# Two transformer layers on one core: attention ordered by token halves, with the maxima's rows of all groups sent into QA by DMA

### What is the reference?

```python
x = x + ln(attn0(ln(x)));  x = x + ln(moe0(ln(x)))
x = x + ln(attn1(ln(x)));  x = x + ln(moe1(ln(x)))
# attention, T = 1024, 16 heads of 16
scores = einsum('bhtd,bhsd->bhts', q, k) * scale         # float32 accuracy
y = softmax(scores + causal) @ v ;  y @ Wo + bo
# experts
top_vals, top_idx = top_k(router(x), 4)
out = sum over the four of gate * (silu(x Wg) * (x Wu)) Wd  +  shared expert
```

### What was edited?

The groups are now (token half, head group): all four head groups of the first half, then all four of the second, in 48 steps of the same size as before. Projection, rotation, splitting and copies go by half; one copy holds 8 heads of 512 tokens in place of 4 heads of 1,024. A list orders the work of all engines from the norm ahead of attention to the shared expert. The second half's projection stands between the first maxima, the first half's output projection, norms, router and top-4 between steps 32 and 44, and those of the second half after the steps, mixed with the shared expert. The rows of all eight groups go out on the SyncE queue (`SUMMED_ROWS` is empty; the selector matmul on `sel` runs for no group). The sums after the experts are read and normed by halves.

```diff
-    out = [(0, b) for b in range(TPC)]
-    for b in range(TPC):
-        out += [(1, b), (1, TPC + b)]
+GROUPS = [(c, g) for c in range(NC) for g in range(NG)]
+BLOCKS = (tuple(range(TPC)), tuple(b for x in range(TPC) for b in (x, TPC + x)))
+STEPS = [(n, b) for n, (c, _) in enumerate(GROUPS) for b in BLOCKS[c]]
+SUMMED_ROWS = ()
+BEYOND = 2
+LEAD = 3
+MIDDLE = {32: ("yt0", "yt1"), 33: ("oproj0",), 34: ("oproj1",), 36: ("stA",), 37: ("nA",), 38: ("stB",),
+          40: ("xnorm",), 41: ("ft0", "ft1"), 43: ("router",), 44: ("topk",)}
+def schedule(L):
+    out, rest = front(L)          # front, back: lists of the work ahead of and behind the steps
...
+    for n in range(NGR):
+        stream += units[n][BEYOND if n else 0:]
+        nxt = units[n + 1][:BEYOND] if n + 1 < NGR else []
+        stream += nxt + [("rows", n)]
+        need.append(len(stream))
...
+    points = [(0, need[0])] + [(FIRST[n] - LEAD, need[n]) for n in range(TPC, NGR)]
...
+    for st in range(NSTEP + 2):
+        more = stream[at:max(at, reach(st))]
...
+        out += [middle(0, x) for x in MIDDLE.get(st, ())]
+    out.append(("turn", NGR - 1))
+    return out + [middle(1, x) if isinstance(x, str) else x for x in back(L)]
...
+        def max_rows(eng, L, n):
+            c, g = GROUPS[n]
             for j in range(NSH):
                 eng.dma_start(QA[KQ + j:KQ + j + 1, HG * g:HG * (g + 1), c * CH:(c + 1) * CH],
-                              mT[HG * j:HG * (j + 1), c * CH:(c + 1) * CH]).then_inc(S(f"max_rows{L}_{c}"), 16)
+                              mT[HG * j:HG * (j + 1), n % 2, :]).then_inc(S(f"max_rows{L}_{n % 2}"), 16)
...
+                def copies(c, m):
+                    t = slice(c * CH, (c + 1) * CH)
+                    for part in range(PARTS):
+                        for j, (dst, those) in enumerate(((QA, Q_PARTS), (KA, K_PARTS))):
...
+                            for r in range(NPROD):
+                                if those[r] == part:
+                                    sp.dma_start(dst[DH * r:DH * (r + 1), HM * m:HM * (m + 1), t], parts[:, m, j, part, :])\
+                                      .then_inc(S(f"qa_rows{L}_{m}"), 16)
-                                        sp.dma_start(dst[DH * r:DH * (r + 1), HG * g:HG * (g + 1), :],
-                                                     part_of(m, j, part)[GP * e:GP * (e + 1), :])\
-                                          .then_inc(S(f"qa_rows{L}_{g}"), 16)
...
+                def rows_out(n):
+                    if n not in SUMMED_ROWS:
+                        sp.wait_ge(S(f"act_out{L}"), OUT_NO[L][("rows", n)])
+                        max_rows(sp, L, n)
+                copies(0, 0)
+                copies(0, 1)
+                for n in range(TPC - 1):
+                    rows_out(n)
+                copies(1, 0)
+                copies(1, 1)
+                rows_out(TPC - 1)
...
+                for n in range(TPC, NGR):
+                    rows_out(n)
...
+                sp.wait_ge(S("added_0"), 16 * (E0[L] + TILES[L]) // 2)
+                sums(0, 0)
+                sp.wait_ge(S("added_1"), 16 * (E0[L] + TILES[L]) // 2)
+                sums(1, 0)
+                sums(0, 1)
+                sums(1, 1)
```

More of the change, by code:

```diff
@@ new lines, in back @@
+def back(L):
+    if L == 0:
+        return ["yt0", "yt1", "oproj0", "oproj1", ("up", 0), "stA", ("up", 1), "nA", ("silu", 0), "stB", ("mult", 0),
+                ("silu", 1), "xnorm", ("mult", 1), "ft0", "ft1", "router", "topk", ("gates",),
+                ("counts",), ("ranks",), ("up", 2), ("begins",), ("up", 3), ("slots",), ("silu", 2), ("silu", 3),
+                ("mult", 2), ("mult", 3)] + [("down", i) for i in range(NT)]
+    out = ["yt0", "yt1", "oproj0", "oproj1", ("up", 0), ("up", 1), "stA", "nA", ("silu", 0), ("silu", 1), "stB",
+           ("mult", 0), ("mult", 1), ("up", 2), "xnorm", ("silu", 2), ("up", 3), "ft0", "ft1", "router", ("mult", 2),
+           "topk", ("silu", 3), ("gates",), ("mult", 3), ("up", 4), ("ranks",), ("up", 5), ("slots",)]
+    for u in range(4, 2 * (SFULL[1] + 1)):
+        if u >= 6:
+            out.append(("up", u))
+        out += [("silu", u), ("mult", u)]
+        if u >= 7 and u - 7 < TPC:
+            out.append(("down", u - 7))
+    return out + [("down", i) for i in range(TPC, NT)]
@@ new lines, in schedule, with reach @@
+def schedule(L):
+    out, rest = front(L)
+    stream, need, cost = [], [], []
+    units = [[("max", n, u) for u in range(len(MAX_UNITS[c]))] for n, (c, _) in enumerate(GROUPS)]
+    for n in range(NGR):
[3 more added lines that the diff above has]
+        need.append(len(stream))
+    for x in stream:
+        cost.append((cost[-1] if cost else 0) + (MAX_UNITS[GROUPS[x[1]][0]][x[2]][5] + 128 if x[0] == "max" else 0))
+    points = [(0, need[0])] + [(FIRST[n] - LEAD, need[n]) for n in range(TPC, NGR)]
+    def reach(st):
+        if st >= points[-1][0]:
+            return len(stream)
+        (s0, a), (s1, b) = next((x, y) for x, y in zip(points, points[1:]) if x[0] <= st < y[0])
+        to = cost[a - 1] + (cost[b - 1] - cost[a - 1]) * (st + 1 - s0) / (s1 - s0)
+        return max(a, sum(x <= to for x in cost))
+    at = 0
+    out += rest[:2]
+    rest = rest[2:]
+    while at < need[0]:
+        out.append(stream[at])
+        at += 1
+        if rest:
+            out.append(rest.pop(0))
+    out += rest
+    for st in range(NSTEP + 2):
+        more = stream[at:max(at, reach(st))]
+        at += len(more)
+        n = STEPS[st][0] if st < NSTEP else NGR
+        if n and st == FIRST[n] + 3:
+            more.append(("turn", n - 1))
@@ L149, in schedule @@
         out += more
[L150 to L166, removed]
@@ new lines, in schedule, with empties @@
+    out.append(("turn", NGR - 1))
+    return out + [middle(1, x) if isinstance(x, str) else x for x in back(L)]
+SCHEDULE = [schedule(L) for L in range(2)]
+EMPTIES = {"max": "dve", "rows": "act", "turn": "dve", "proj": "act", "vpair": "act", "oproj": "act", "router": "dve",
+           "counts": "dve", "ranks": "dve", "begins": "dve"}
+def empties(L, x):
+    if x[0] in ("xt", "yt", "ft"):
+        return ("act", "dve")[x[2]]
+    return ("act", "dve")[L] if x[0] == "down" else EMPTIES.get(x[0])
@@ new lines, with number @@
+UNITS = [[x for x in SCHEDULE[L] if empties(L, x)] for L in range(2)]
+UNIT_NO = [{x: n for n, x in enumerate(UNITS[L])} for L in range(2)]
+OUT_NO = [{x: sum(empties(L, y) == empties(L, x) for y in UNITS[L][:n + 1]) for n, x in enumerate(UNITS[L])}
+          for L in range(2)]
+def number(kind, keep=lambda L, x: True):
+    return [{x: n for n, x in enumerate(y for y in SCHEDULE[L] if y[0] == kind and keep(L, y))} for L in range(2)]
+PROJ_NO, PART_NO, ROPE_NO = number("proj"), number("part"), number("rope")
@@ new lines, in taker @@
+def taker(x):
+    return "dve" if x[1] == 0 and x[2] == 0 else "pool"
+TAKEN_NO = {who: number("part", lambda L, x, who=who: taker(x) == who) for who in ("dve", "pool")}
+NPART = {who: [len(TAKEN_NO[who][L]) for L in range(2)] for who in TAKEN_NO}
+SCALES = [("ln", "stA", "stB"), ("sumA", "sumS", "sumB", "stA", "stB")]
+SCALE_ITEMS = [(L, x) for L in range(2) for x in SCHEDULE[L] if x[0] in SCALES[L]]
+SCALED = {x: n + 1 for n, x in enumerate(SCALE_ITEMS)}
+NORM_TILES = [{"norm": TPC // 2, "nA": TPC, "xnorm": TPC // 2}, {"norm": TPC // 2, "sumN": TPC, "nA": TPC, "xnorm": TPC}]
@@ L191 @@
+NORM_ITEMS = [(L, x) for L in range(2) for x in SCHEDULE[L] if x[0] in NORM_TILES[L]]
+NORMED = {x: sum(NORM_TILES[L][y[0]] for L, y in NORM_ITEMS[:n]) for n, x in enumerate(NORM_ITEMS)}
+HALF_ITEMS = [(L, x) for L, x in NORM_ITEMS if NORM_TILES[L][x[0]] < TPC]
+NORMED_DVE = {x: TPC // 2 * (n + 1) for n, x in enumerate(HALF_ITEMS)}
+SCALED_ALL, NORMED_ALL = len(SCALE_ITEMS), sum(NORM_TILES[L][x[0]] for L, x in NORM_ITEMS)
 class Chain:
@@ L434, in _ @@
[L434 to L452, removed]
-                    if L == 0 and g >= 1:
-                        for i in range(g - 1, sum(TILES) // 8, NG - 1):
-                            empty_slots(*((0, 8 * i) if 8 * i < TILES[0] else (1, 8 * i - TILES[0])))
@@ L457, in _ @@
+                for m in range(KD):
+                    for j in range(2):
+                        sp.wait_ge(*left(L, 1, m, 1, j))
+                expert_constants(L)
+                for n in range(TPC, NGR):
+                    rows_out(n)
+                    for i in range(n - TPC, TILES[L] // 8, TPC):
+                        empty_slots(L, 8 * i)
+                zero_sums(L)
                 if L == 0:
-                    zero_sums(0)
-                    zero_sums(1)
+                    sp.dma_start(cos_t[:, :], a["cos"]).then_inc(S("rope"), 16)
+                    sp.dma_start(sin_t[:, :], a["sin"]).then_inc(S("rope"), 16)
+                    attention_weights(1)
@@ L772, in _, with router @@
-                pe.wait_ge(S(f"w_shared{L}"), 48)
-                srest, erest = SHARED[L] - SFULL[L] * P, INTER[L] - P
```

(263 more changed lines are left out.)

898 lines of the change are left out of this document (418 added, 480 removed).

### What did one profiled run look like?

One profiled execution on the slowest core, in us unless ns is written; L12 is line 12 of the kernel. 1 busy time (PEld: TensorE's weight loads), 2 busy tenths in 40 slices (PEclk: granted clock), 3 DMA queues, 4 the chain that ended last, 5 costly groups with the idle time before them and its releaser, 6 DMA issues.

```text
span 970.9 us, 14673 instructions
## 1 busy us (share of the span) xinstructions
PE 743.7 (77%) x4353; PEld 431.0 (44%) x4353; DVE 483.4 (50%) x1442; ACT 331.3 (34%) x660; POOL 308.1 (32%) x369
## 2 busy tenths in 40 slices
PE   4957999984646898889890545899997499998960
PEld 2423344244215666666660332333424345766640
DVE  3358778126502444434444685878723842334434
ACT  3513566812112222222220332366673321122211
POOL 1401111200473455555552132111110047245550
PEclk9969999995777999999995775899999599999995
DMA  3895535800354999999995079702001111599964
GB/s 84 113 127 66 190 111 153 269 20 0 100 198 140 255 268 246 262 250 259 250 236 143 0 99 124 83 12 92 2 2 43 53 57 39 147 260 235 266 150 135
DMA packets 90107, 134.43 MB, mean 138 GB/s; under 512 B 11355, under 2 KB 68554, under 8 KB 89936
## 3 DMA queue, kind: packets, MB, share of 16 engines
q1 hardware_dynamic: 59280, 101.44, 40.2%
q0 software_dynamic: 16896, 19.37, 11.6%
q10 hardware_dynamic: 13888, 13.06, 5.0%
HBM read 80.74 MB, written 40.06 MB: 124 GB/s over the span
## 4 chain that ended last, share of the span: by engine, by line
PE 36%; POOL 17%; issue 17%; DVE 13%; DMA 10%; ACT 4%; SPq 1%; POOLq 0%; ACTq 0%; DVEq 0%
POOL acc L597 13%; PE ps L722 6%; PE ps L706 6%; DVE mx L1163 5%; PE ps L677 5%; PE ps L783 5%; DMA QA<-mT 4%; PE ps L643 3%; DMA acc<-X,token 3%; POOL slot_rows L585 3%; PE ps L817 2%; PE ps L624 2%; DMA KA<-X 2%; POOL pause L595 2%; ACT X L951 2%
## 5 line engine op out<-in xcount | busy, mean ns | idle before, releaser
L1163 DVE TENSOR_REDUCE mx<-ps 128x1 f32<-128x512 f32 (+3 forms) x304 | 180.9, 656 | 73.2 <-PE ps L680 62.7
L951 ACT ACTIVATE X<-ps 128x1024 f32<-128x1024 f32 (+1 forms) x192 | 146.6, 810 | 109.6 <-PE ps L706 109.1
L597 POOL DMA_INDIRECT acc<-X,token x96 | 149.8, 1561 | 15.1 <-issue 14.9
L840 PE MATMUL ps<-X,KA 128*128 128x128 f32 x1152 | 150.4, 282 | 2.4 <-DMA KA<-in_ex 2.0
L840 PEld LDWEIGHTS ps<-X,KA 128*128 128x128 f32 x1152 | 139.8, 196 | 6.3 <-issue 4.1
L677 PE MATMUL ps<-KA,QA 112*128 112x512 bf16 (+3 forms) x384 | 117.0, 357 | 17.6 <-DMA KA<-X 13.5
L574 POOL TENSOR_SCALAR_AFFINE_SELECT X<-X 128x512 f32<-128x512 f32 x64 | 40.8, 637 | 259.8 <-ACT X L951 259.8
L1366 DVE TENSOR_SCALAR X<-ps,egate 128x256 f32<-128x256 f32 x96 | 46.5, 484 | 147.8 <-DMA acc<-X,token 142.7
L706 PE MATMUL ps<-QA,KA 114*128 114x512 bf16 (+3 forms) x384 | 96.0, 337 | 24.5 <-DMA QA<-mT 20.9
L1019 ACT ACTIVATE X<-ps 128x256 f32<-128x256 f32 x96 | 36.8, 384 | 218.9 <-PE ps L828 95.2
L585 POOL DMA_INDIRECT slot_rows<-xn,slot_i x64 | 64.8, 1013 | 123.2 <-issue 73.5
(11 more groups left out here) (185 smaller groups left out, 856.9 us busy)
## 6 DMA issues: line engine op xcount, KB each, us to landing
KA<-in_ex SPq DMA_DIRECT2D x96, 512.0 KB
slot_rows<-empty SPq DMA_DIRECT2D x12, 1060.0 KB, 9.9
X<-slot_rows ACTq DMA_DIRECT2D x96, 132.5 KB
KA<-in_dn SPq DMA_DIRECT2D x64, 64.0 KB
X<-acc SPq DMA_DIRECT2D x8, 512.0 KB, 4.9
QA<-X SPq DMA_DIRECT2D x28, 128.0 KB, 7.3
KA<-X SPq DMA_DIRECT2D x28, 128.0 KB, 8.6
QA<-w_sdn SPq DMA_DIRECT2D x28, 128.0 KB, 17.7
```

What stands on the lines that cost most here:

```text
L597: pool.indirect_dma_start(out=acc[L][r % 2], out_offset=bass.IndirectOffsetOnAxis(ap=token[:, r:r + 1], axis=0), in_=erows[:, r % 2, :], i ...
L840: mm = pe.matmul(ps[:, 2 + r % 2, m * P:(m + 1) * P], w_ex[:, r, col:col + P], rowsT[:, r % 2, k, :], start=(k == 0), stop=(k == KD - 1))
L951: nc.scalar.activation(probs[:, st % PB, 2 * p:2 * p + 2, off:CH], ps[:, 4 + 2 * p:6 + 2 * p, off:CH], ACT.Exp, scale=SCALE).then_inc(S(f" ...
L1163: v.tensor_reduce(mx[:, part, i, h0:h0 + nh], ps[:, n % RB, 0:nh * w].rearrange("p (h w) -> p h w", h=nh), AX.X, ALU.max)\
```

### What were the times without the change?

| | |
|---|---|
| time, median of 3 | 972.73 us (972.32 to 975.97) |
| profiled execution, its own time | 972.89 us |
| its span in the profile | 970.9 us |
| granted TensorE clock, mean | 0.893 |
| TensorE matmul busy | 743.7 us (77%) |
| VectorE / ScalarE / GpSimd busy | 483.4 / 331.3 / 308.1 us |

### What was expected?

Where the change acts, chains and copies were taken to bound the kernel, not steady TensorE work. Savings of 14 + 22 + 20 + 17 + 2 - 12 = 63 us gave 910 us, range 875 to 945.

### What happened to the run time?

The kernel now needs 2.9% more time.

The changed kernel takes 999.96 us (median of 10, 993.01 to 1007.76); the kernel before, on the same chips, 972.53 us (966.52 to 977.33). The ratio is 1.0286, 95% interval 1.0246 to 1.0326: 2.9% slower, where 910 us was forecast. The profiled execution took 1003.7 us, its span is 1001.8 us.

A forecast was written before the change was run, and what follows sets the result against it.

The forecast's parts named there:

- I take back 6 us a layer for TensorE waiting in mid-attention: Mid-attention, both layers: second half's copies queue behind the third group's rows, fourth group's rows behind them; 12 us lost in all.
- 14 us off the start in layer 0, 22 in layer 1: Before attention: only the first token half must be normed, projected, split and copied; saves 14 us and 22 us.
- TensorE full: Inside attention: TensorE is busy 73.73 of 79 us, so reordering that part buys nothing.
- 20 us off behind attention in layer 0 and 17 in layer 1: After attention: a chain over one half saves 20 of 50 us; layer 1, gaps filled with shared expert work, 17.
- queued behind copies of the other groups: Kernel before, first group: maxima's rows wait behind other groups' copies, taking 12.00 us (layer 0) and 12.56 us (layer 1).
- half-length pieces copied at half the rate: Strongest slow case: the 28 copies slow down, TensorE stands some 35 us per layer at reduced clock; about 985 us.
- The tail, taken by halves, gives 2: End of the kernel: taking the tail by halves saves 2 us.

### Why was the prediction wrong?

The main cause of the measured outcome is the place of the second half's copies on the queue. They are issued behind the third group's rows, so the maxima of the second half's first group wait for them: 14.9 us in layer 0 and 15.0 in layer 1, with 3.3 us in each for rows that are not there yet, and a granted clock of 0.75 over the stretch of 41 us around it in layer 0. With the rows of the first three groups left out of the scores, so that the copies follow one another without a pause and no work is added, the kernel takes 965.24 us, ratio to before 0.9948, against 999.96 us and 1.0286 for the changed kernel. That is 3.4%, some 33 us: more than the whole loss of 27 us.

That explains the loss, but not all of the miss. By the two traces, forecast and measurement lie 94 us apart (63 us less forecast, 31 more measured): 37.6 us at the starts, 37.1 us between the first and the last score, 14.2 us behind attention, 5.1 us in the experts and the tail.

- "I take back 6 us a layer for TensorE waiting in mid-attention" named this very mechanism and mis-sized it. Leaving the rows out made the stretch from the first to the last score 16.1 us shorter in layer 0 and 17.9 in layer 1. The size was in reach: 28 copies of 128 KB at the 125 GB/s of the copying stretch before take an estimated 29 us, and by the new order TensorE has little to do meanwhile, since the first half's steps are short and the second half's maxima are next (busy 4.08 of the 19 us from 88 to 107 us).
- "14 us off the start in layer 0, 22 in layer 1" failed: the first score came 4.0 us later in layer 0, and only 2.4 us sooner after the sums in layer 1. The prediction said that only the first half has to be ready; the order list puts the second half's projection and splitting among the first group's maxima, and the splitting waits for the first half's copies to leave the shared buffer (ScalarE idle 4.52 and 7.21 us in layer 0). With those items put behind the maxima the first score came at 55.4 in place of 70.9 us, but the time didn't fall (ratio 1.0315): the second half's copies still left at 86.92 us in place of 88.22, behind the third group's rows. Where the rows were left out as well, the starts were 18.3 us (layer 0) and 24.6 us (layer 1) shorter than in the kernel before, which is more than was forecast. But the stretch from the first to the last score was then 22.4 and 22.7 us longer than before, with TensorE busy 23.5 and 17.8 us longer in it. Against the kernel with the rows left out alone, the two starts together were 40 us shorter and the time 9 us. So the step that failed is to count the second half's projection and splitting as gone once they no longer stand ahead of the first score. They have to be done inside attention, where the prediction itself had TensorE full (73.73 of 79 us).
- "20 us off behind attention in layer 0 and 17 in layer 1" came to 11.3 and 11.5 us. And it was booked as free, by the same error: the first half's output projection, norms and router were moved into attention. In layer 0 between 170 and 228 us its transposes, projection and bias take 2.13, 4.39 and 2.78 us of TensorE, 9.3 in all, and waits of the scores for ScalarE rise from 1.7 to 5.1 us. With the rows left out, where TensorE no longer waits for copies among the scores, these still took 9.9 us longer than before in layer 0 and 5.2 in layer 1, which eats most of the one gain and nearly half of the other. Even with the rows left out and the second half's projection put behind the start, the kernel took 955.93 us, 1.5% below the kernel before, not the 6.5% that was forecast.
- "queued behind copies of the other groups", of the 12 us that the first group's rows take in the kernel before, is not quite so: they go by ScalarE's queue there, and the copies by SyncE's. What they share is the DMA engines (share 1.08 in 50 to 67 us).
- The way to the slow side that was named, half-length pieces copied at half the rate, did not happen: 118 GB/s in 25 to 50 us of the changed kernel at a DMA share of 1.16, against 125 GB/s at 1.03 in the copying stretch before. The time given for it, 985 us, was near only by chance.
- "The tail, taken by halves, gives 2" was wrong in sign in the two traces: it took 1.4 us more.

Repairs that keep the arithmetic whole didn't suffice. With the rows sent by ScalarE's queue the copies left at once, but the rows then took 11.75 us among them (992.29 us). A selector product, a matmul on `sel` that adds the rows of the first three groups in place of sending them, took the wait away but put 12.2 us of TensorE work into 69 to 112 us of layer 0, part of it at half clock (1001.28 us). The selector product and the later projection together gave 984.52 us, still 1.3% above the kernel before.

Not settled: no run took away the wait for the copies alone, with the rows still sent and landing as fast as in the changed kernel. Giving each half buffers of its own for the parts, which might let both halves be copied ahead of the first rows without ScalarE's waits, wasn't tried; nor was a cheaper way to bring the rows in.

### What carries over to other kernels?

When work is reordered by halves, follow each shared queue and each shared buffer in its new order before counting any gain: the copies that the second half needs were held by three pairs of 4 KB transfers ahead of them, and an earlier start was worth nothing until these were out of the way. Work that is moved into a stretch where an engine is already full isn't hidden there: of the 40 us by which the later projection shortened the two starts, once the copies were free, 9 reached the end. And when an experiment takes a wait away by adding work to the engine that waited, it doesn't show what the wait cost; leave the work out, too, and say so.

### What did the hardware show that was not expected?

TensorE can be recorded as busy without a break and still have half its clock. With the selector product, whose matmuls multiply only 8 rows and are 11 of the 67 in this stretch (5.07 us of its time), TensorE was busy 17.00 of 17.00 us in 71 to 88 us at a granted clock of 0.50, the 1.2 GHz level:

```profile
45.00:71.00 26.00, 19.52 (x69) 9.88 (x67) 6.86 (x13) 6.49 (x11) 6.76 (x6) 0.70 1.16 120
71.00:88.00 17.00, 17.00 (x67) 6.14 (x67) 6.95 (x13) 4.97 (x7) 1.91 (x3) 0.50 0.90 92
```

With the same order and no selector, the stretch ahead is alike (busy 19.46 of 26 us at 0.70), but then TensorE was busy 16.74 of 17 us with its clock granted at 0.95:

```profile
45.00:71.00 26.00, 19.46 (x72) 10.39 (x71) 7.30 (x14) 7.51 (x12) 6.75 (x6) 0.70 1.16 120
71.00:88.00 17.00, 16.74 (x141) 8.62 (x140) 15.94 (x32) 9.63 (x15) 3.62 (x6) 0.95 0.89 91
```

So the selector product cost about 36 us by the two medians (1001.28 against 965.24 us); its matmuls' own busy time is 32.8 us over both layers, part of it at half clock. Among the first steps the two kernels differ in these matmuls and in the factor of the exponentials; no run varied the matmuls' rows, so what held the clock down stays open.
